# Leaving out the filling matmuls on zeros in an AdaLN, Mamba and mixture-of-experts layer

### Which function is being tuned?

```python
h = _layernorm(x) * (1 + ca) + sa
proj = einsum('blh,ph->blp', h, in_proj_w); u, gate = split(proj, 2)
u = silu(causal_conv4(u) + conv_b)
dt_r, Bm, Cm = split(einsum('bdl,pd->blp', u, x_proj_w), [128, 144])
dt = softplus(einsum('blr,dr->bld', dt_r, dt_proj_w) + dt_proj_b)
state = exp(dt * A) * state + (dt * u) * B      # per token, 16 states
y = (state . C + u * D) * silu(gate)
x = x + ga * einsum('bld,hd->blh', y, out_proj_w)

h = _layernorm(x) * (1 + cb) + sb
logits = h @ gate_w.T;  topv, topi = top_k(logits, 8);  W = scatter(softmax(topv))
out = sum_e ((silu(h @ gate_e) * (h @ up_e)) * W[:, e]) @ down_e  + shared expert
x = x + gb * out
```

### Which lines change?

All five calls of `keep_busy`, and the function, are taken out. The tile of zeros stays, since `open_sums` uses it to clear two banks of PSUM, and so does the wait for it.

```diff
                 pe.wait_ge(zeros_ready, 1)
-                keep_busy(bank[7], 8)
                 pe.wait_ge(cond_in, 16 * (KH + 1))
                 pe.wait_ge(silu_c_rep, 1)
                 modulation(SA, GA).then_inc(mod_ready, 1)
-                keep_busy(bank[7], 8)
                 pe.wait_ge(ident_ready, 2)
-
-            def keep_busy(ps, count):
-
-
-                for _ in range(count):
-                    mm(ps[:], zeros_bf[:, 0:P], zeros_bf[:], start=True, stop=True)
...
                         router(m, k)
-                        if k == 1:
-                            keep_busy(w_ps, 6)
-                        elif k == SLOTS:
+                        if k == SLOTS:
                             pe.wait_ge(w_fm_ready, p)
                             if scan:
                                 pe.wait_ge(z_read, (p + 1) * DB)
                             open_sums(out_ps)
-                            if not scan:
-                                keep_busy(bank[7], 14)
...
                 if not moe:
                     sum_states(BODIES - 1, SLOTS - 1)
-                    keep_busy(bank[4], 14)
                 last = PAIRS - 1
...
                 if not moe:
-                    keep_busy(bank[4], 24)
+                    pass
                 if scan:
                     norm_transposes(p)
```

### Where does the old version spend its time?

The page is one execution under the profiler, slowest core; times in us unless marked ns, Lnnn a source line. Parts: engine busy times, 40 slices in busy tenths (PEclk is TensorE's granted clock), DMA queues, the critical chain, the costliest instruction groups (busy, mean ns, idle before and its releaser), DMA issues.

```text
span 1146.9 us, 10776 instructions
## 1 busy us (share of the span) xinstructions
PE 983.8 (86%) x2392; PEld 430.4 (38%) x2392; DVE 938.6 (82%) x1253; ACT 396.3 (35%) x639; POOL 638.7 (56%) x530
## 2 busy tenths in 40 slices
PE   7756775858989988958989988969999999999997
PEld 3222222523333433623433433623333355444443
DVE  5899999799999899699999899699999975443443
ACT  3434464233443632233443632243333312111111
POOL 0178788276878857076878857079888840000000
PEclk8988899988999999998999989989999999999999
DMA  4211121323544542332644542334555532443441
GB/s 153 58 46 55 55 66 37 110 87 89 154 129 130 153 128 82 116 115 79 163 129 129 154 128 83 103 109 137 165 155 161 159 115 74 133 131 121 136 120 64
DMA packets 84496, 129.44 MB, mean 113 GB/s; under 512 B 11740, under 2 KB 32860, under 8 KB 84324
## 3 DMA queue, kind: packets, MB, share of 16 engines
q1 hardware_dynamic: 84144, 128.41, 37.8%
q10 hardware_dynamic: 308, 0.54, 0.2%
HBM read 126.01 MB, written 2.90 MB: 112 GB/s over the span
## 4 chain that ended last, share of the span: by engine, by line
DVE 37%; PE 31%; issue 9%; ACT 2%; DVEq 1%; ACTq 0%
DVE states L942 11%; PE bank L1316 9%; PE bank L1305 9%; DVE d_bu L927 8%; PE bank L1294 7%; DVE inter L969 4%; DVE bank L959 4%; DVE act L950 3%; PE bank L1352 2%; ACT bank L592 1%; PE bank L1265 1%; DVE bank L879 1%; DVE dt L908 1%; PE bank L1289 1%; DVE z_gate L849 1%
## 5 line engine op out<-in xcount | busy, mean ns | idle before, releaser
L474 POOL TENSOR_TENSOR prod<-states,c_repl 128x512 f32<-128x512 f32 x256 | 354.1, 1388 | 216.5 <-DVE states L942 215.5
L942 DVE TENSOR_TENSOR_SCAN states<-bank,carry,d_bu 128x512 f32<-128x512 f32 x248 | 313.3, 1276 | 28.0 <-DVE d_bu L927 14.0
L592 ACT ACTIVATE bank<-dt,a_neg 128x512 f32<-128x512 f32 x256 | 176.2, 690 | 401.3 <-DVE states L942 401.0
L1305 PE MATMUL bank<-h_moe,w_gu 128*128 128x512 f32 x512 | 258.2, 628 | 56.4 <-DVE bank L959 56.1
L1294 PE MATMUL bank<-h_moe,w_gu 128*128 128x512 f32 x512 | 251.8, 615 | 10.5 <-issue 8.1
L483 POOL TENSOR_TENSOR y<-y,prod 128x512 f32<-128x512 f32 x192 | 245.8, 1280 | 17.5 <-ACT y L699 1.5
L1316 PE MATMUL bank<-inter,w_down 128*128 128x512 f32 (+1 forms) x528 | 248.3, 593 | 1.4 <-DVE inter L969 1.4
L1305 PEld LDWEIGHTS bank<-h_moe,w_gu 128*128 128x128 f32 x512 | 95.1, 195 | 203.8 <-DVE bank L959 105.5
L606 ACT ACTIVATE act<-bank 128x512 f32<-128x512 f32 x132 | 77.1, 584 | 229.6 <-PE bank L1294 206.9
L1294 PEld LDWEIGHTS bank<-h_moe,w_gu 128*128 128x128 f32 x512 | 97.2, 197 | 143.3 <-issue 126.4
L959 DVE TENSOR_TENSOR bank<-act,bank 128x512 f32<-128x512 f32 x132 | 91.8, 696 | 70.5 <-PE bank L1305 60.0
(11 more groups left out here) (158 smaller groups left out, 651.2 us busy)
## 6 DMA issues: line engine op xcount, KB each, us to landing
w_gu<-pair_w SPq DMA_DIRECT2D x132, 256.0 KB, 2.7
w_rep<-w_scratch SPq DMA_DIRECT2D x264, 128.0 KB, 3.0
w_down<-pair_w SPq DMA_DIRECT2D x132, 128.0 KB, 2.5
b_rep<-bc_scratch SPq DMA_DIRECT2D x64, 256.0 KB, 4.2
c_repl<-bc_scratch SPq DMA_DIRECT2D x64, 256.0 KB, 4.6
x_tok<-x_in SPq DMA_DIRECT2D x4, 512.0 KB, 3.5
out_dram<-x_mid SPq DMA_DIRECT2D x4, 512.0 KB, 3.1
w_in<-in_proj SPq DMA_DIRECT2D x1, 1024.0 KB, 7.8
```

The costliest lines, as they stand in the source:

```text
L474: nc.gpsimd.tensor_tensor(prod[:, r, e, :], states[:, hf, d, :], c_repl[:, hf, :], ALU.mult).then_inc(prod_done[hf], 1)
L592: nc.scalar.activation(da_bank(p, i, e)[:], dt[p % 2][:, d, :], ACT.Exp, scale=a_neg[:, d, bass.ds(i * HALVES + c // 2, 1)]).then_inc(da_r ...
L942: v.tensor_tensor_scan(states[:, hf, d, :], da_bank(p, i, e)[:], d_input[:, e, :], carry[:, d, bass.ds(i * HALVES + hf, 1)], ALU.mult, ALU ...
L1305: last = mm(up_ps[:], w_gu[:, s, k * 2 * P + P:(k + 1) * 2 * P], h_moe[:, k, :], start=(k == 0), stop=(k == KH - 1))
```

### How long did it take before?

| | |
|---|---|
| median of 3 runs | 1148.52 us |
| profiled execution | 1148.71 us, span 1146.9 us |
| TensorE matmul (PE) busy | 983.8 us (86%) |
| VectorE (DVE) busy | 938.6 us (82%) |
| GpSimd (POOL) busy | 638.7 us (56%) |
| ScalarE (ACT) busy | 396.3 us (35%) |
| matmuls on zeros | 100, of them 92 from `keep_busy` |
| stage 4, 1000 to 1146 us: PE, DVE busy | 140.66 us, 57.41 us |
| stage 2, 320 to 460 us: PE, DVE busy | 124.63 us, 128.64 us |
| granted TensorE clock at 10 to 13, 18 to 24 us | 0.50, 1.00 |
| granted TensorE clock at 206 to 216, 216 to 228 us | 0.83, 1.00 |
| granted TensorE clock at 962 to 980 us | 1.00 |

### What was predicted before the run?

TensorE was taken to bound the kernel in the last stage. The terms -3.1 + 1.2 + 0.4 + 1.0 = -0.5 us, and +0.3 us for a clock fall there, gave 1148.3 us, between 1145.7 and 1151.3.

### Did it help?

New time over old: 1.0022, so close to no change.

The changed kernel takes 1151.65 us (median of 16 runs, 1149.14 to 1153.28) against 1148.67 us before (median of 16 runs, 1147.42 to 1149.85): 2.98 us more by the medians and 2.5 us by the means (1151.21 against 1148.73). The ratio, taken over all runs, is 1.0022 with a 95% interval of 1.0013 to 1.0030: it is slower by a little over 0.2%.

The account below looks back on a forecast made before the run.

Parts of the forecast that it names:

- The setup: Input projection: first passes at half clock, VectorE's convolution about 1.4 us later, less 0.2 us: +1.2 us.
- The end of stage 0: Output projection and norm transposes lose clock without the fills: +0.4 us and +1.0 us.
- the transposes of the layer norm: End of stage 0, at 222.18: eight norm transposes would take 2.1 us instead of 1.09: +1.0 us.
- the fills ahead of the output projection: End of stage 0, at 207.00: fills did not keep the clock there, so losing them adds some 0.4 us.
- The last stage: TensorE bounds the kernel there; two groups of fills lie on the chain, gains of about 3.1 us together.
- the six: Last stage, at 963.71: they delay gate, up and the transposes of the router's weights by 1.30 us.
- the fourteen: Last stage, 974.53 to 977.55: the next gate's product is done at 975.63, so 1.9 us come back.
- The allowance of 0.3 us for a fall of the clock: Last stage: +0.3 us for the chance that the clock falls there too.

### Why was the prediction wrong?

The forecast was 1148.3 us, between 1145.7 and 1151.3, with no change within 0.2% the likeliest; measured were 1151.65 us against 1148.67 before. Its sum had a gain of 3.1 us in the last stage against losses of 1.2 us in the setup and 1.4 us at the end of stage 0, and 0.3 us for a fall of the clock in the last stage. The losses came and were somewhat larger; of the gain 1.3 us came in the changed kernel's profile, and on balance over the runs nothing.

**The main cause.** Without the filling matmuls TensorE works longer at 1.2 GHz instead of 2.4 GHz in the two places where VectorE waits for it before any experts run: the setup and the end of stage 0, the stage without experts. With the fills left out in these two places alone, and kept everywhere else, the kernel took 1152.11 us against 1148.63: 3.5 us more (ratio 1.0031, 1.0018 to 1.0043), as much as the whole change or a little more. Left out singly they cost 1.5 us (setup, 1150.49 against 1149.02) and 2.1 us (end of stage 0, 1151.15 against 1149.02). No wait behind them took the delay up: with both left out it was 3.00 us at the first scan of stage 1 and 3.02 us at the last output projection, 710 us later.

**The setup: right.** That the clock would still be at half when the input projection starts, and VectorE's convolution would start 1.2 us later, was the right mechanism. The projection took 9.04 us instead of 7.13, and the convolution started 1.79 us later in the changed kernel's profile. Over eleven profiles, counted from TensorE's first matmul, which starts when a loaded input lets it, the delay is 1.28 us on average (13.64 against 12.36): the size was right too.

**The end of stage 0: half seen.** That the transposes of the layer norm would run at half clock was right (1.97 us instead of 1.09; 0.65 us at the scan, where 1.0 was forecast). That the fills ahead of the output projection were worth only 0.4 us, because it ran partly at half clock with them too (8.66 us), was mis-sized. The 8.66 us came from a single profile. In six profiles with the fourteen fills ahead of it the projection took 8.66, 7.17, 8.72, 7.17, 8.78 and 7.17 us; in five without, 8.64, 9.75, 8.75, 9.11 and 8.81. With the fills the clock was up throughout in three of the six, without them in none of the five; the means differ by 1.1 us. By the medians it is 0.8 us: 2.1 us for all fills at the end of stage 0, 1.3 of them for those behind the projection (1149.92 against 1148.63).

**The last stage: the step that failed.** The forecast took the two groups of fills on the chain of waits at their length: 1.3 us for the six and 1.9 us for the fourteen, about 3.1 us together. With both left out, and all others kept, the kernel took 1149.07 us against 1149.02: nothing. The six had next to nothing to give, and the fourteen were mis-sized.
- The six stood ahead of the gate matmuls of the first expert pair. They were on the chain, but another wait ended just beside them: VectorE adds the transposed output of the chunk before into x_mid, out of the two PSUM banks that gate and up write next, and was done at 964.59 us (963.31 + 1.28). The gate behind the six started at 964.84. At most 0.25 us could come back; 0.19 us did in the changed kernel's profile. Worse, in two of the three profiles without them the clock fell at this place and the gate took 3.53 and 3.65 us instead of 1.88. With only the sixes left out the kernel lost 1.5 us (1150.16 against 1148.63).
- The fourteen stood ahead of the gate matmuls of the third pair, and they did give something back: 1.29 us in the changed kernel's profile, and 1.4 us (1147.26 against 1148.63) with these fourteen alone left out, where 1.9 was forecast; the interval of that run, 0.9983 to 1.0001, just reaches no change. The gate waits for VectorE's product of the first pair, which needs the router's weights out of a DMA through HBM, and this product came 2.52 us later than before where the work ahead of it came 2.20 us later. The rest of the difference is that the forecast counted from the end of the fourteen on the chain (977.55), where the gate had started at 977.39, and that the gate starts 0.15 us behind the product. The gain can be lost again: in one of the five profiles without the fourteen the clock fell behind the pause and that cost 1.8 us.
- The allowance of 0.3 us for a fall of the clock was far too small for the stage in which every microsecond of TensorE counts.

**What stays open.** The changed kernel's runs lie in two groups, 1149.1 to 1149.8 and 1151.6 to 1153.3 us. A first guess was that in the upper group the clock fell at the place where the sixes had been. With the sixes put back into the changed kernel both groups were still there (1149.57 to 1150.22 and 1151.72 to 1153.16 us), so that is not the cause. In both kernels the granted clock, averaged over a run, is lower in the upper group (0.942 to 0.947 against 0.945 to 0.952), but the averages do not tell where it fell. One pair of profiles does for itself: the upper-group run with the sixes back ended 3.7 us behind the changed kernel's lower-group run. Of this 0.9 us was there at the start of the last stage, 0.4 us came as the gate of the third pair started later, 1.7 us from the clock's fall at the place of the fourteen, and 0.7 us from the last eight transposes, which ran at half clock (1.97 us instead of 1.09). These eight took 1.94 to 1.97 us in six of the eleven profiles and 1.09 in four, whatever fills were there. Whether the other runs divide in the same way was not settled. Nor is it shown why leaving out the sixes costs 1.5 us alone, while putting them back into the changed kernel brought nothing (by the medians 3.6 us above the kernel before in the same runs, against 3.0 for the changed kernel; by the means 2.8 against 2.5).

The Trainium skill, page "TensorE: Matmul & The Clock Gate", section "What's actually happening", says that "the default state is throttled, and activity releases the throttle"; the traces agree: TensorE's first matmuls, at 8.31 us, take 0.55 us a pair in the changed kernel, and the same pairs 0.36 us where the clock is up (at 27.94 us in the kernel before, granted clock 1.00).

### What carries over to other kernels?

A matmul that nobody reads is worth what its place makes it: ahead of work that another engine waits for, it can buy the clock, though not in every run; on a chain that TensorE sets, it costs its length only if nothing else ends beside it. Before taking such a group at its length, look for the second wait that ends there, in this kernel 0.25 us ahead of it. And where the clock decides, one profile is one draw: the same 32 matmuls behind the same fills took 7.17 us in three profiles and 8.7 in three others, so price such a term from several profiles or leave the range wide.

### What did the runs show of the hardware?

- Short pauses are enough for the clock to fall, and not always: behind pauses of 0.78 and 0.94 us the gate ran at half clock in two profiles (3.53 and 3.65 us) and at full clock in a third (1.98 us). Nor does the length of the pause alone decide: ahead of the output projection of stage 0, behind the same fourteen fills, the clock fell at pauses of 2.49 to 2.61 us (three profiles, 8.66 to 8.78 us) and stayed up at pauses of 3.00 us (two profiles, 7.17 us). The Trainium skill, page "TensorE: Matmul & The Clock Gate", section "What's actually happening", says that the window of the chip's activity monitor "doesn't reset when your kernel starts"; the runs agree in so far as programs that are alike in this place met both cases.
- How soon the clock rises differs as much. In the changed kernel it was still at half for the first four of the sixteen passes of the input projection (3.78 us from 16.72), after sixteen matmuls of one column each (8.31 to 11.86 us) and eight transposes (1.94 us from 13.91). At the end of stage 0 the output projection starts at 208.74 us after a pause of 5.66 us; the clock is 0.57 at 208 to 212 us and 1.00 at 212 to 216. In the five profiles without the fills ahead of it this projection took 8.64 to 9.75 us.
- The clock column of the profile reads 1.00 from 16 to 20 us in the changed kernel although four passes take 3.78 us there, as long as at half clock. There the durations tell the clock and the column does not.
